# Involution stage: the padded copy's low halves stored from ScalarE's queue, the high halves from the sync engine

## What was changed

The four stores of the low halves leave the sync engine's sequence and become a new function on ScalarE, called after the high part in each sample, and twice ahead of the loop. The sync engine no longer waits for the low part before it issues the high halves. The count of transfers and bytes is the same, and all eight still count on one semaphore.

```diff
--- before.py
+++ after.py
@@ -1402,15 +1402,13 @@
             def store_padded(n, q, half):
 
                 sp.wait_ge(high_ready, n + 1)
-                sp.wait_ge(low_ready, n + 1)
                 at_least(sp, windows_in[q], half * 128)
-                for hl in range(2):
-                    for b in range(2):
-                        for h in range(2):
-                            start = (q * 2 + hl) * part + ((3 + 16 * h) * 2 + (1 - b)) * line + (1 + b) * 64
-                            dst = bass.AP(padded.tensor, start, [[2 * line, 16], [64, 16], [1, 64]])
-                            src = parts[q][:, 2 * b + h:2 * b + h + 5:4, hl, :]
-                            sp.dma_start(dst, src).then_inc(padded_out[q], 16)
+                for b in range(2):
+                    for h in range(2):
+                        start = q * 2 * part + ((3 + 16 * h) * 2 + (1 - b)) * line + (1 + b) * 64
+                        dst = bass.AP(padded.tensor, start, [[2 * line, 16], [64, 16], [1, 64]])
+                        src = parts[q][:, 2 * b + h:2 * b + h + 5:4, 0, :]
+                        sp.dma_start(dst, src).then_inc(padded_out[q], 16)
 
             def load_windows(n, q, half):
 
@@ -1519,6 +1517,17 @@
                 at_least(act, padded_out[q], half * 128)
                 nc.scalar.activation(parts[q][:, :, 0, :], by_token(normed), ACT.Copy).then_inc(high_ready, 1)
 
+            def store_low(n, q, half):
+
+                act.wait_ge(low_ready, n + 1)
+                at_least(act, windows_in[q], half * 128)
+                for b in range(2):
+                    for h in range(2):
+                        start = (q * 2 + 1) * part + ((3 + 16 * h) * 2 + (1 - b)) * line + (1 + b) * 64
+                        dst = bass.AP(padded.tensor, start, [[2 * line, 16], [64, 16], [1, 64]])
+                        src = parts[q][:, 2 * b + h:2 * b + h + 5:4, 1, :]
+                        nc.scalar.dma_start(dst, src).then_inc(padded_out[q], 16)
+
             def channels(n):
 
                 act.wait_ge(x_turned, n + 1)
@@ -1551,6 +1560,7 @@
                     make_t(i + 1, 1 - q)
                 if left > 1:
                     high_part(i + 2, q, half + 1)
+                    store_low(i + 2, q, half + 1)
                 if left > 2:
                     load_x(i + 3, 1 - q)
 
@@ -1562,10 +1572,13 @@
             nc.scalar.activation(identity16[:, :], identity[:, :], ACT.Copy).then_inc(identity_ready, 1)
             for whole, high, low in splits:
                 nc.scalar.activation(high[:, :], whole[:, :], ACT.Copy).then_inc(split_hi, 1)
+            act.wait_ge(cleared, 16)
+            store_low(0, 0, 0)
             square(1)
             high_part(1, 1, 0)
             channels(0)
             make_t(0, 0)
+            store_low(1, 1, 0)
             if samples > 2:
                 load_x(2, 0)
             over_samples(act, samples, sample)
```

## The computation

```python
def _L1_conv_ref(x, w1, b1, w2, b2):
    ...
    t = jax.nn.relu(jnp.einsum('bchw,oc->bohw', x, w1) + b1[None, :, None, None])
    weight = jnp.einsum('bohw,ko->bkhw', t, w2) + b2[None, :, None, None]
    weight = weight.reshape(b, G, K * K, h, w)
    ...
    out = jnp.einsum('bgkhw,bgckhw->bgchw', weight, patches)
    return out.reshape(b, c, h, w)
...
x = x + _L0_conv_ref(_ln_c(x), ...)
t = _to_tokens(x)
t = t + _L0_ffn_ref(_ln_t(t), ...)
x = _from_tokens(t, x)
x = x + _L1_conv_ref(_ln_c(x), L1_conv_w1, L1_conv_b1, L1_conv_w2, L1_conv_b2)
t = _to_tokens(x)
t = t + _L1_ffn_ref(_ln_t(t), ...)
```

## The kernel as it stood

| | |
|---|---|
| median of 3 runs (lowest to highest) | 3653.26 us (3651.13 to 3654.31) |
| the profiled execution's own time | 3652.43 us |
| its span in the profile | 3650.6 us |
| busy in the span: TensorE, VectorE, ScalarE, GpSimd | 94%, 63%, 49%, 46% |
| mean granted TensorE clock | 0.981 |
| involution stage: its first load issued, last convolution matmul | 1967.1 us, 2563.7 us |
| TensorE (PE) waiting for window loads, 1990 to 2566 us | 6.0 us in 2 waits, longest 5.5 us |
| VectorE waiting for the convolution, same stretch | 227.9 us in 128 waits |
| DVE product row like that of 2236.26 us, one sample later | 2253.61 us (17.35 us on) |

### Profiler output for the unedited kernel

The page is one execution under the profiler, slowest core; times in us unless marked ns, Lnnn a source line. Parts: engine busy times, 40 slices in busy tenths (PEclk is TensorE's granted clock), DMA queues, the critical chain, the costliest instruction groups (busy, mean ns, idle before and its releaser), DMA issues. The chain is left out here.

```text
span 3650.6 us, 79131 instructions
## 1 busy us (share of the span) xinstructions
PE 3448.2 (94%) x27148; PEld 1394.5 (38%) x27148; DVE 2307.0 (63%) x4213; ACT 1786.3 (49%) x3139; POOL 1687.1 (46%) x1924
## 2 busy tenths in 40 slices
PE   5999879999999999999996999999599999999999
PEld 2444423333333333333332444444233333333333
DVE  4544268888888888888885566665344444444443
ACT  4655334444444444444442222232367666666665
POOL 5543135544544455544453333332455555555553
PEclk9999989999999999999997999999799999999999
DMA  3444344444444444444445677776333444433432
GB/s 104 137 146 130 126 121 103 114 108 110 109 106 111 109 108 109 107 111 109 106 109 104 102 118 120 114 117 99 93 84 87 96 93 96 95 83 82 94 91 56
DMA packets 268886, 385.07 MB, mean 105 GB/s; under 512 B 134272, under 2 KB 158720, under 8 KB 268288
## 3 DMA queue, kind: packets, MB, share of 16 engines
q1 hardware_dynamic: 264064, 373.97, 45.5%
q10 hardware_dynamic: 4608, 8.39, 0.8%
HBM read 326.96 MB, written 55.27 MB: 105 GB/s over the span
## 5 line engine op out<-in xcount | busy, mean ns | idle before, releaser
L353 POOL TENSOR_TENSOR F_total<-F_total,F_weighted 128x512 f32<-128x512 f32 x640 | 813.4, 1271 | 1044.0 <-DVE F_weighted L573 704.0
L714 PE MATMUL F_h_bank<-F_xs,F_w_hi 128*128 128x512 f16 x3072 | 1171.6, 381 | 31.6 <-DVE F_hidden L552 24.2
L715 PE MATMUL F_h_bank<-F_xs,F_w_lo 128*128 128x512 f16 x3072 | 1167.8, 380 | 0.0
L422 ACT ACTIVATE F_silu<-F_h_bank 128x512 f32<-128x512 f32 x1024 | 604.0, 596 | 810.3 <-PE F_h_bank L715 806.5
L725 PE MATMUL F_o_bank<-F_hidden,F_w_out 128*64 128x512 f32 x4096 | 994.7, 606 | 0.8 <-ACT F_hidden L418 0.8
L552 DVE TENSOR_TENSOR F_hidden<-F_silu,F_h_bank 128x512 f32<-128x512 f32 x1024 | 689.5, 684 | 194.7 <-ACT F_silu L422 185.4
L418 ACT ACTIVATE F_hidden<-F_h_bank,F_b 128x512 f32<-128x512 f32 x1024 | 637.4, 685 | 305.0 <-PE F_h_bank L715 301.8
L714 PEld LDWEIGHTS F_h_bank<-F_xs,F_w_hi 128*128 128x128 f16 x3072 | 301.6, 98 | 620.1 <-issue 210.1
L1593 DVE TENSOR_TENSOR C_products<-C_y_bank,C_t 128x512 f32<-128x512 f32 x512 | 318.0, 683 | 227.9 <-PE C_y_bank L1656 227.9
L725 PEld LDWEIGHTS F_o_bank<-F_hidden,F_w_out 128*64 128x64 f32 x4096 | 248.8, 136 | 513.5 <-issue 411.9
L715 PEld LDWEIGHTS F_h_bank<-F_xs,F_w_lo 128*128 128x128 f16 x3072 | 301.1, 98 | 275.7 <-issue 2.7
(11 more groups left out here) (160 smaller groups left out, 3306.5 us busy)
## 6 DMA issues: line engine op xcount, KB each, us to landing
F_gate_bc<-gate_rows SPq DMA_DIRECT2D x768, 256.0 KB, 6.6
C_windows<-padded SPq DMA_DIRECT2D x256, 152.0 KB, 5.8
A_w<-kernels SPq DMA_DIRECT2D x128, 144.0 KB, 3.0
A_x_cm<-in_x SPq DMA_DIRECT2D x64, 128.0 KB, 2.9
A_x_half<-in_x SPq DMA_DIRECT2D x64, 128.0 KB
rows<-A_out SPq DMA_DIRECT2D x32, 256.0 KB, 2.0
F_x_ln<-rows SPq DMA_DIRECT2D x32, 256.0 KB, 11.5
F_x<-rows SPq DMA_DIRECT2D x32, 256.0 KB, 7.2
```

What stands on the lines that cost most here:

```text
L353: nc.gpsimd.tensor_tensor(total[:, c, :], total[:, c, :], weighted[:, k % 2, :], ALU.add).then_inc(added, 1)
L422: nc.scalar.activation(silu[:, u % 4, :], h_bank[:, u % 2, :], ACT.Silu).then_inc(silu_ready, 1)
L714: nc.tensor.matmul(dst, w_hi[m][:, w:w + 128], cols, start=True, stop=False)
L715: nc.tensor.matmul(dst, w_lo[m][:, w:w + 128], cols, start=False, stop=True).then_inc(h2_ready if m else h1_ready, 1)
```

## Forecast, written ahead of the run

TensorE was taken to set the pace in the involution stage, with only the first sample's store and window load on the path: 3653.3 - 1.6 is about 3651.7 us, range 3648.5 to 3657, chance of same 0.85.

## On the chip

Change in run time: -0.14%.

| | before | after |
|---|---|---|
| median of 22 runs (lowest to highest) | 3652.01 us (3648.45 to 3658.24) | 3647.68 us (3643.94 to 3653.67) |
| the profiled execution's own time | 3652.43 us | 3643.94 us |
| its span in the profile | 3650.6 us | 3642.2 us |
| first convolution matmul of the stage | 1996.97 us | 1993.88 us |
| from it to the end of the stage's last matmul | 570.65 us | 564.60 us |

The ratio of the times is 0.9986, with a 95% interval of 0.998 to 0.9992: 5.1 us faster by this ratio, between 2.9 and 7.3; the two medians alone differ by 4.3 us. The profile after is of the fastest of its 22 executions and the one before of a middling one, so the 8.4 us between their spans overstate the change. They split into 3.1 us before the stage's first convolution and 6.0 us inside the stage (0.7 us come back elsewhere).

A forecast was written before the change was run, and what follows sets the result against it.

The forecast's parts named there:

- stores that reach the padded copy sooner give nothing back in the middle of the stage: Involution stage after the first convolution: windows already land before they are wanted, TensorE's short waits are for VectorE's products; no gain.
- The start: First sample's store, then its window load: two queues issue four stores each, so the window load starts some 1.6 us sooner.
- The price on ScalarE: Each sample: low-part wait and four stores delay the next x, about 0.8 us slack left; slower case 14 us in all.

## Afterwards

### Why the prediction was wrong

The forecast was 3651.7 us, 1.6 us under the kernel before, and no measurable change. The kernel became 5.1 us faster (ratio 0.9986, 0.998 to 0.9992), with a median of 3647.68 us.

**The step that failed** is "stores that reach the padded copy sooner give nothing back in the middle of the stage". It holds for the samples in which the loop repeats: their period is 17.355 us before and 17.352 after. It doesn't hold for the eight samples in which TensorE runs new code, four at each end of the stage. There, in the kernel before, TensorE stops four times for 1.3 to 2.7 us with nothing in the profile that it waits for, and each stop ends some 3 us after a 16 KB instruction transfer began. The forecast took the short waits behind the first convolution for waits for VectorE's products, which are of 0.2 us at most, and passed over the profile's row for "issue" (waits for nothing that the profile shows): it put at nothing what that row holds. The row fell from 7.6 to 3.5 us from 2004 to 2554 us, and the two stretches of 3.4 us at half the clock that followed such stalls are gone. (Half of those 6.8 us is lost by estimate, so the two terms, 4.1 and 3.4 us, more than cover the 6.0 us by which the two profiles differ inside the stage.)

**The main cause** of the gain, besides the earlier start, is that the change shortens these stalls, as it moves data traffic away from the instruction transfers. Window loads start 2.6 us earlier in each sample, because the stores ahead of them do, and the load of x starts 4.8 us later, because ScalarE first waits for the low part and issues four stores. In the fourth sample the share of the DMA engines from 12 to 14 us behind its first matmul fell from 1.02 to 0.60, and from 14 to 16 us from 0.80 to 0.07.

The runs show it so. With the change in the loop alone, the stretch from the stage's first to last matmul was 564.8 us, against 567.1 and 570.7 in two profiles of the kernel before and 564.6 with the whole change; with the change ahead of the loop alone it was 569.9. The times of these two kernels, 0.9992 and 0.9996 of the kernel before, can't be told from 1, so how the 5.1 us divide between the start and the stalls is not settled. With the loop written out, so that all 32 samples run new code, the change took the kernel from 3679.82 to 3659.77 us; in the profiles the waits for "issue" fell from 14.3 to 3.7 us, and waits of 3.5 us for late windows went as well. With x put back early in that kernel, about 9 of these 20 us were lost again by the medians; as the intervals touch, how much is due to x and how much to the earlier windows stays open.

That it is the data traffic that delays the instructions is an association and not a test of its own. The nine profiles taken have 372 such transfers in the stage's samples, the first and the last left out. Of the 149 that began after 3 us in which the DMA engines' share was 0.9 or more, 46 had a stall of over 0.3 us behind them; of the other 223, 4 had. Most of the 149 come at one place in the sample; among the transfers that began 8 to 16 us into it alone, it is 45 of 122 against 4 of 38. That the transfers are TensorE's code is read from their count (three of 16 KB a sample in new code, none in 422 us of the repeated loop) and from these stalls; the profile doesn't name their engine.

The Trainium skill, "Runtime: NRT & Kernel Launch", section "Instruction fetch mechanics", says that an engine's instruction memory is refilled in 16 KiB blocks by a DMA queue of its own, a cost that is mostly hidden. The trace agrees on the 16 KB and shows them on a queue apart from the data's, and it has places where the cost isn't hidden: up to 3.7 us at one block, with the DMA engines at a share of over 1.0 in the 3 us before its transfer began (the kernel with the change ahead of the loop alone). The section also says that kernels prefer full unrolling to branches. Here the measurement decides otherwise: written out, the kernel before took 3679.82 us, 0.76% more.

**The start: right mechanism, a term too small.** The forecast gave 1.6 us for the first windows, by two queues that issue four stores each. The profiles show 3.1 us: 2.5 by an earlier issue and 0.6 by a quicker landing (10.42 us instead of 11.03). The forecast let ScalarE's stores begin when the activation before them ends, at 1980.28 us. They were issued from 1979.30, as soon as the low part was there, beside the running activation. The quicker landing may be chance, as it was 11.7 us in a second profile of the kernel before. The change ahead of the loop alone showed 2.1 to 2.8 us at the start and no gain in the time that can be told from zero (0.9987 to 1.0005).

**The price on ScalarE: right while the loop repeats.** The forecast had the next x go later by ScalarE's wait and four issues, and land with about 0.8 us to spare. The four issues took 2.58 us on its queue, as reckoned from the sync engine's 0.65 us each, and x was issued 1.45 us into the next sample. It landed in 2.8 us instead of the 4.0 that were reckoned with; in a sample in the middle of the stage the share of the DMA engines behind its issue was 0.59 over 3 us, against 0.95 over 4 us before. VectorE's products waited 1.22 us for TensorE as before. Outside the repeated loop the row sum waited for x twice, 1.9 us in all, in a stage that was faster all the same.

**The range** of 3648.5 to 3657 us missed by 0.8 us, since only the waits that the stores feed directly were priced.

### What to carry to other kernels

Read the "issue" waits of the engine that sets the pace, and where they stand: in code that runs for the first time they can be, as it seems here, instruction transfers behind one's own loads. There, the time at which a bulk load is issued can count even if its data come long before they are wanted. To see whether such a small effect is real, multiply it: writing the loop out turned some 5 us into 20.

### What the runs showed of the hardware

- A 16 KB instruction transfer took 0.9 to 1.8 us. Stalls of TensorE at such blocks ran up to 3.7 us, and most blocks had none: 50 of 372 had one of over 0.3 us, 46 of them behind 3 us with the DMA engines' share at 0.9 or more.
- A stall of 2.1 us and one of 2.7 us before were each followed by 3.4 us at the clock's lower level (1.2 GHz); stalls of up to 0.9 us after were not. Its length alone does not settle it: with the loop written out and the old stores, one of 1.9 us was followed by 3.4 us at the lower level, and one of 2.7 us (2130.0 to 2132.7 us) was not.
- ScalarE issues a DMA transfer while its preceding activation still runs: 0.03 us after the start of one of 1.04 us.
- A store of 32 KB took 0.65 us to issue on either queue, and two queues issuing at once took hardly longer (2.57 and 2.70 us for four each).
